# A two-layer graph network on one core: where the first convolution's sums are formed, the last two node updates, and the places of the second convolution's rows

### What is the reference?

```python
h = relu(layernorm(x))
msg  = relu(concat(h[src], edge_attr) @ W_msg + b_msg)          # one message per edge
mean = segment_sum(msg, dst) / max(segment_sum(1, dst), 1)
u = layernorm(concat(h, mean) @ W_upd + b_upd) * gamma + beta
x = x + relu(u + h)
h = relu(layernorm(x))
# two graph convolutions; a self loop is added to every node
conv(v, W, b) = D^-1/2 (A + I) D^-1/2 (v @ W) + b               # A[dst, src] counts edges
h = relu(conv(h, W1, b1))                                       # 16 features
x = x + conv(h, W2, b2)                                         # 128 features
```

### What does the change do?

Every quad of source tiles is read back from DRAM by columns inside the main loop, one quad per four iterations. Three iterations then form its products with all target rows known by then (`sum_batch`, two batches of up to ten rows in each), and VectorE adds them to `conv` (`read_batch`, `add_batch`). This covers quads 0 to 9. The last nine source tiles are done behind the loop (`add_last`). The last two tiles are updated side by side (`end_updates`). The second convolution takes whole rows of 49 blocks in place of two triangles, through 18 places in buffers that come free one after another (`load_row`). Four tiles are turned at once and multiplied with a block-diagonal `W2` that has the bias as one more row. The loop is written out in full, and ScalarE's copies of `hT` and `aggT` (`h_now`, `sum_now`) go away.

```diff
         def over_iterations(eng, emit):
-            for k in range(4):
+            for k in range(NT):
                 emit(k, k % 2, k // 2)
-            with eng.Fori(2, NT // 2) as i:
-                emit(i * 2, 0, i)
-                emit(i * 2 + 1, 1, i)
-            emit(NT - 1, 0, NT // 2)
...
+        batches = {}
+        for quad in range(LAST_QUAD):
+            rows = rows_of(quad)
+            for j in range(3):
+                lo, hi = rows * j // 3, rows * (j + 1) // 3
+                mid = min(lo + COLS, hi)
+                for n, d0, d1 in ((6, lo, mid), (7, mid, hi)):
+                    if d1 > d0:
+                        batches[quad * QT + QT + 4 + j, n] = (len(batches), quad, d0, d1)
...
             # SyncE
                         load_edges(k + 1, c)
+                        if c == 1 and k % QT == QT - 1 and k > QT:
+                            load_columns(k // QT - 1)
...
+                def load_columns(quad):
+                    rows = rows_of(quad)
+                    wait_stored(rows)
+                    at_least(sp, cols_done, batches_until(quad * QT + QT + 3))
+                    sp.dma_start(in_spare[:, 0:rows * QT * P].bitcast(U8).rearrange("p (d n) -> p d n", d=rows),
+                                 adjacency[0:rows, :, quad * QT * P:(quad + 1) * QT * P].rearrange("d p n -> p d n"))\
+                      .then_inc(columns_in, 16)
...
+                def load_row(t):
+                    u = t % SLOTS_2
+                    if t == 2:
+                        sp.wait_ge(joined, (NT - 1) * NG + LG)
+                    if t == 7:
+                        sp.wait_ge(half_done, NT * WINDOWS)
+                    if t == 8:
+                        sp.wait_ge(scattered, (NT - 1) * NG + LG)
+                    if t == 9:
+                        sp.wait_ge(late_pe, 2)
+                    if t == 10:
+                        sp.wait_ge(spare_used, 1)
+                    if t == 14:
+                        sp.wait_ge(finals, len(final_banks))
+                    if t >= SLOTS_2:
+                        sp.wait_ge(sums_done, step_of_tile[t - SLOTS_2] + 1)
+                    sp.dma_start(slots[u].bitcast(U8), adjacency[t:t + 1, :, :].rearrange("a p n -> (a p) n"))\
+                      .then_inc(row_in[u], 16)
...
             # VectorE
+                def read_batch(at):
+                    b, quad, d0, d1 = batches[at]
+                    dve.wait_ge(cols_done, b + 1)
+                    at_least(dve, cols_added, b - 1)
+                    dve.tensor_reduce(col_sums[:, b % 2, 0:d1 - d0, :], by_part(upd, d1 - d0), AX.X, ALU.add)\
+                       .then_inc(cols_read, 1)
+                def add_batch(at):
+                    b, quad, d0, d1 = batches[at]
+                    dve.wait_ge(cols_read, b + 1)
+                    at_least(dve, cols_added, b)
+                    dve.wait_ge(z_added, d1)
+                    dve.tensor_tensor(conv[:, d0:d1, :], conv[:, d0:d1, :], col_sums[:, b % 2, 0:d1 - d0, :], ALU.add)\
+                       .then_inc(cols_added, 1)
+                def column_batches(k, n, j):
+                    if (n, j) == (7, 3):
+                        read_batch((k, 6))
+                    if (n, j) == (0, 1):
+                        add_batch((k - 1, 6))
+                    if (n, j) == (0, 3):
+                        read_batch((k - 1, 7))
+                    if (n, j) == (1, 2):
+                        add_batch((k - 1, 7))
...
+                def first_rows(b):          # five batches of up to ten tiles
+                    dve.wait_ge(finals, b + 1)
+                    row_step(dve.tensor_reduce(row, by_part(final_banks[b], tiles), AX.X, ALU.add))
+                    row_step(dve.tensor_tensor(row, row, wide(dinv[:, nodes], HID), ALU.mult))
+                    row_step(dve.tensor_tensor(row, row, conv[:, nodes, :], ALU.add))
+                    row_step(dve.scalar_tensor_tensor(z, row, 0.0, wide(dinv[:, nodes], HID), ALU.max, ALU.mult))
+                    row_step(dve.tensor_copy(to[:, :, 0, :], z))
+                    row_step(dve.tensor_tensor(row, z, to[:, :, 0, :], ALU.subtract))
+                    row_step(dve.tensor_copy(to[:, :, 1, :], row))
+                    row_step(dve.tensor_tensor(row, row, to[:, :, 1, :], ALU.subtract))
+                    row_step(dve.tensor_copy(to[:, :, 2, :], row))
+                    dve.sem_inc(rows_split, 1)
...
+                row_step = Chain(dve, row_steps)
+                end_updates()
+                for b in range(len(final_banks)):
+                    first_rows(b)
+                find_miss()
+                for s in range(len(STEPS)):
+                    second_rows(s)
+                    if s:
+                        add_rows(s - 1)
...
             # TensorE
                         degree(k, q, n)
                         update(k, n)
+                        sum_batch(k, n)
                         if ahead:
                             join(*ahead)
+                def sum_batch(k, n):
+                    b, quad, d0, d1 = batches[k, n]
+                    pe.wait_ge(columns_in, 16 * (quad + 1))
+                    if n == 6:
+                        pe.wait_ge(*step_of(u_dve, U_DVE, k - 2, 6))
+                    at_least(pe, cols_read, b)
+                    for d in range(d0, d1):
+                        sources = range(max(quad * QT, d - BAND + 1), quad * QT + QT)
+                        for a in sources:
+                            at = d * QT + a - quad * QT
+                            last = pe.matmul(upd[:, (d - d0) * SPLIT:(d - d0 + 1) * SPLIT], in_spare[:, at * P:at * P + P],
+                                             parts[0][:, a, 0:SPLIT], start=a == sources[0], stop=a == sources[-1])
+                    last.then_inc(cols_done, 1)
...
+                def row_sums(s):
+                    first, tiles = STEPS[s]
+                    at_least(pe, sums_read, s - 2)
+                    for t in range(tiles):
+                        if t == tiles // 2:
+                            turn_rows(s - 1)
+                        if first + t < NT - 2:
+                            pe.wait_ge(row_in[(first + t) % SLOTS_2], 16 * ((first + t) // SLOTS_2 + 1))
+                        for a in range(NT):
+                            last = pe.matmul(sum_banks[s % 3][:, t * SPLIT:(t + 1) * SPLIT], row_block(first + t, a),
+                                             parts[1][:, a, :], start=a == 0, stop=a == NT - 1)
+                    last.then_inc(sums_done, 1)
+                    multiply_rows(s - 1)
...
-                for k in range(NT, NT + 3):
-                    for n in range(NG):
-                        degree(k, k % 2, n)
-                        update(k, n)
...
-                upper_sums(0)
-                for s in range(1, len(STEPS)):
-                    upper_sums(s)
-                    upper_rows(s)
-                for s in range(len(STEPS)):
-                    lower_rows(s)
-                turn_rows(len(STEPS) - 1)
-                multiply(len(STEPS) - 1)
+                end_updates()               # last two tiles, add_last over sources 40 to 48
+                first_sums()                # second convolution's first eight rows, as first_rows gives its sources
+                turn_rows(0)
+                multiply_rows(0)
+                for s in range(AHEAD, len(STEPS)):
+                    row_sums(s)
+                turn_rows(len(STEPS) - 1)
+                multiply_rows(len(STEPS) - 1)
```

More of the change, by code:

```diff
@@ L275, in window_base_of @@
             return node_base[:, bass.ds(m, 1)]
[L278 to L307, removed]
+        assert NT - FULL == 1 and QUADS * QT == FULL and BAND <= QT
@@ new lines, in batches_until, with last_block @@
+        def batches_until(k):
+            return sum(b <= k for b, _ in batches)
+        LATE = NT - LAST_QUAD * QT - QT
+        in_h = hT[:, :, :].rearrange("p n f -> p (n f)").bitcast(FP8)
+        in_sums = aggT[:, :].bitcast(FP8)
+        H_ROWS = (NT - 2) * P * 4 // (LATE * P)
+        SUM_ROWS = NT - 2 - H_ROWS
+        def last_block(d, a):
+            if d >= NT - 2:
+                return cells[:, d % 2, :, :, :].rearrange("p a w d -> p a (w d)")[:, a, :]
+            if a < NT - LATE:
+                at = d * QT + a - LAST_QUAD * QT
+                return in_spare[:, at * P:at * P + P]
+            room, row = (in_h, d) if d < H_ROWS else (in_sums, d - H_ROWS)
+            at = row * LATE + a - (NT - LATE)
+            return room[:, at * P:at * P + P]
@@ new lines, in gnn_kernel, with final_rows @@
+        final_banks = [bank[0], bank[1], bank[2], bank[6], bank[7]]
+        assert len(final_banks) * COLS >= NT > (len(final_banks) - 1) * COLS
+        def final_rows(b):
+            return range(b * COLS, min(b * COLS + COLS, NT))
+        ROW = NT * P
+        in_work = work[:, :].bitcast(FP8)
```

(133 more changed lines are left out.)

414 lines of the change are left out of this document (212 added, 202 removed).

### Where does the old version spend its time?

The page is one execution under the profiler, slowest core; times in us unless marked ns, Lnnn a source line. Parts: engine busy times, 40 slices in busy tenths (PEclk is TensorE's granted clock), DMA queues, the critical chain, the costliest instruction groups (busy, mean ns, idle before and its releaser), DMA issues. The chain is left out here.

```text
span 2273.8 us, 61342 instructions
## 1 busy us (share of the span) xinstructions
PE 1894.9 (83%) x16345; PEld 1436.4 (63%) x16345; DVE 1505.2 (66%) x7448; ACT 1041.9 (46%) x2435; POOL 1536.1 (68%) x1587
## 2 busy tenths in 40 slices
PE   4599888888888888888988888889888898875787
PEld 3277666666666666666666666666666666664776
DVE  5587666766766767677677676667767677665424
ACT  4065554545554455454554544545554455443001
POOL 1777777777777777777777777777777777770001
PEclk9799999999999999999999999999999999996887
DMA  6344444444444444444444444444444444453763
GB/s 189 102 146 136 130 117 133 127 127 130 115 134 120 134 129 116 134 121 132 129 116 135 120 132 124 122 134 120 123 129 127 129 124 125 124 157 123 285 250 136
DMA packets 240728, 309.20 MB, mean 136 GB/s; under 512 B 157187, under 2 KB 173824, under 8 KB 240313
## 3 DMA queue, kind: packets, MB, share of 16 engines
q1 hardware_dynamic: 188098, 200.22, 28.8%
q0 software_dynamic: 51008, 105.73, 17.6%
q10 hardware_dynamic: 1332, 0.48, 0.1%
HBM read 258.92 MB, written 47.35 MB: 135 GB/s over the span
## 5 line engine op out<-in xcount | busy, mean ns | idle before, releaser
L411 POOL DMA_INDIRECT work<-y_table,src_rows x1563 | 1519.1, 972 | 524.8 <-issue 462.7
L580 DVE TENSOR_SCALAR cell_hot<-cell_key,cell_of 128x392 bf16<-128x392 f16 x2352 | 651.7, 330 | 49.5 <-issue 41.1
L925 PE MATMUL bank<-work,wu_cat 128*128 128x512 f32 (+1 forms) x782 | 469.4, 684 | 239.9 <-DMA work<-y_table,src_rows 239.2
L807 ACT ACTIVATE cells<-cell_banks 128x784 fp8e4<-128x784 f32 x392 | 322.7, 823 | 610.4 <-PE cell_banks L934 610.4
L917 PEld LDWEIGHTS bank<-wm_bot,work 128*128 128x128 f32 x3126 | 449.2, 208 | 207.6 <-issue 207.6
L934 PE MATMUL cell_banks<-cell_hot,low_hot 128*128 128x392 bf16 x2352 | 484.0, 341 | 42.6 <-DVE low_hot L583 41.8
L583 DVE TENSOR_SCALAR low_hot<-iota_b,keys 128x128 bf16<-128x128 bf16 x2352 | 488.0, 277 | 0.0
L917 PE MATMUL bank<-wm_bot,work 128*128 128x128 f32 x3126 | 447.8, 291 | 0.0
L947 PEld LDWEIGHTS bank<-hot,msgs 128*128 128x128 f32 x3126 | 404.2, 194 | 33.9 <-DVE aggT L594 6.6
L793 ACT ACTIVATE msgs<-bank 128x512 f32<-128x512 f32 x391 | 233.3, 597 | 417.1 <-PE bank L925 416.6
L947 PE MATMUL bank<-hot,msgs 128*128 128x48 f32 x3126 | 391.7, 269 | 0.2 <-DVE aggT L594 0.2
(11 more groups left out here) (177 smaller groups left out, 1264.5 us busy)
## 6 DMA issues: line engine op xcount, KB each, us to landing
work<-in_edges_T SPq DMA_DIRECT2D x196, 512.0 KB, 4.7
adjacency<-cells SPq DMA_DIRECT2D x48, 784.0 KB
work<-y_table,src_rows POOLq DMA_INDIRECT x1563
keys<-fields SPq DMA_DIRECT2D x784, 4.5 KB
y_table<-work SPq DMA_DIRECT2D x7, 448.0 KB, 6.2
spare<-adjacency SPq DMA_DIRECT2D x1, 3136.0 KB, 11.5
work<-adjacency SPq DMA_DIRECT2D x1, 3072.0 KB, 11.9
out_nodes<-cells POOLq DMA_DIRECT2D x12, 256.0 KB, 2.6
```

Of the source, the lines that this page charges most:

```text
L411: pool.indirect_dma_start(gathered[n][:, t, :], None, y_table[:, :], bass.IndirectOffsetOnAxis(ap=src_rows[:, q, n * GT + t:n * GT + t + 1 ...
L580: dve.tensor_scalar(cell_hot[:, w % HB, t, :], cell_key[:, :], cell_of[:, q, w, t:t + 1], None, ALU.is_equal)
L807: act.activation(cells[:, q, :, 2 * p:2 * p + 2, :].rearrange("p a w d -> p w a d"), pair.rearrange("p w (a d) -> p w a d", d=SUB), ACT.Co ...
L925: pe.matmul(pm[n % 2][:, 0:c * D], ident, gathered[n][:, 0:c, :].rearrange("p t f -> p (t f)"), start=False, stop=True).then_inc(joined, 1)
```

### How long did it take before?

| | before |
|---|---|
| time, median of 3 runs (lowest to highest) | 2277.82 us (2275.16 to 2278.1) |
| the profiled execution: its time, its span | 2275.58 us, 2273.8 us |
| busy share PE, PEld, DVE, ACT, POOL | 83%, 63%, 66%, 46%, 68% |
| POOL in 40 slices, tenths | 7 in slices 2 to 36, then 0 |
| DMA, mean over the span | 136 GB/s (309.20 MB) |
| gathers (line 411, POOL) | 1563, 972 ns each, 524.8 us idle before them, of it 462.7 issue |
| joins (line 925, PE) | 782 records, 469.4 us busy, 239.9 us idle before them, of it 239.2 for the gathers |

### Did it help?

The kernel now needs 2.7% less time.

| | before | after |
|---|---|---|
| time, median (lowest to highest), 4 runs each | 2277.85 us (2275.16 to 2278.1) | 2217.03 us (2213.74 to 2217.97) |
| profiled execution: time, span | 2275.58, 2273.8 us | 2217.97, 2216.3 us |
| DMA, mean over the span | 136 GB/s (309.20 MB) | 147 GB/s (326.03 MB) |
| gathers on GpSimd | 1563, 972 ns | 1563, 975 ns |

The ratio of the times is 0.9733 (95% interval 0.972 to 0.9745). The forecast was 2216 us.

A forecast was written before the change was run, and what follows sets the result against it. It took the loop as paced by GpSimd, its length kept: 2062 + 24 (drain) + 22 (first rows) + 5 (miss count, first turn) + 79 (rows) + 11 (turns, products) = 2203 us, plus a 13 us end: 2216 us, range 2194 to 2246 us.

The forecast's parts named there:

- The loop is paced by GpSimd and keeps its length: Main loop: GpSimd issues 40 gathers in 50 us; 900 added pairs cost at most 2.1 us per 40 us iteration, within TensorE's slack.
- The last half (the last product of the adjacency counts) is multiplied near 2062 us: End of the main loop: with the loop's length kept, the last half is multiplied near 2062 us.
- the drain of the last updates: Behind the loop: the last updates become one side-by-side chain of about 24 us, estimated from durations of single operations.
- 22 us for five batches of first rows: After the drain: five batches, a chain of nine VectorE steps each, with TensorE waiting, 22 us.
- 5 us for the miss count and the first turn: After the batches of first rows: miss count and first turn add 5 us.
- 41 rows of 49 pairs at 39 ns, 79 us: Second convolution's row sums behind the loop: 41 rows of 49 pairs at 39 ns a pair take 79 us.
- The rows arrive ahead of their use: Row loads: 0.80 MB each in 2.5 us at 327 GB/s, so 47 rows from 2062 us are in by 2180 us.
- Four turns and four products become one and one: Second convolution, per quad: turns and products (0.31 and 0.33 us each) fall to about 1 us; eleven take 11 us.
- The end takes 13 us after the last sums: End of the span: the old end took 16 us, store included; the new, smaller last step takes 13 us.

### Why was the prediction right, and which steps in it were not?

**The main cause.** The change gains because adjacency products of the first convolution leave the path behind the loop for TensorE's waits in a loop that GpSimd paces. Such a product of 48 columns with its weight load is a pair here. With the column sums and their loads left out of the loop the kernel took 2217.21 us against 2217.03 us with them, so the loop takes them for nothing, within some 7 us. With the sums left out and 900 such pairs put behind the loop it took 2242.94 us, 25.7 us more than with the sums left out alone (its five runs lay between 2232.71 and 2246.78 us). That is 25.7 us of the gain of 60.8 us, measured. Another 322 pairs (420 for the last nine source tiles, less the 98 that need the last two) now stand in the drain, while VectorE works on the last two tiles. At the measured 29 ns a pair they are worth 9 us, which is an estimate.

**Point by point.**

- *The loop is paced by GpSimd and keeps its length.* Right. GpSimd issued 40 gathers in 50 us before and after. In the traces the last gather ended between 2045.8 and 2059.3 us, the two runs without column sums among them; the 5 us between before and after lies within that.
- *The last half (the last product of the adjacency counts) is multiplied near 2062 us, and the drain of the last updates, up to the last tile's `z`, shrinks to about 24 us.* The effect was right and the moments were not. Already before, the last half ended at 2066.5 us, which I had read too early; after, it ended at 2070.6 us. From there to `z` it took 27.4 us before and 18.0 us after. From the last gather the saving is 10.3 us. The errors cancelled: `z` was forecast for 2086 us and came at 2088.6 us.
- *22 us for five batches of first rows behind the drain, and 5 us for the miss count and the first turn.* Together 23.9 us (2088.6 to 2112.5 us), close to the 27 us forecast.
- *41 rows of 49 pairs at 39 ns, 79 us.* This step failed, although the sum came out: the row sums, with turns and products, took 86 us for a forecast of 90 us. The 39 ns (638 pairs in 25 us of the kernel before) had been read as TensorE's price of a pair. It was a mean of three things: pairs at 26 to 27 ns at the full clock, pairs at 37 ns in stretches at the lower one, and stops of 1 to 3.5 us that stand multiples of 256 records (instructions of TensorE in the trace) apart, at which the next 16,384-byte packet of instructions had not arrived in time. Two neighbouring stretches of the kernel before show the two levels (start:end, length, PE, PEld, DVE, ACT, POOL, granted clock, DMA share, GB/s):

```profile
2126.30:2129.70 3.40, 3.40 (x93) 3.40 (x88) 0.58 (x3) 0.00 (x0) 0.00 (x0) 0.50 1.04 430
...
2129.70:2143.40 13.70, 9.25 (x351) 8.97 (x348) 5.29 (x23) 0.00 (x0) 0.00 (x0) 1.00 0.77 294
```

In the kernel after, beside the row loads (395 GB/s), the row sums ran at 50 ns a product, and behind them at 31 ns with turns included. Loading a quarter of each row brought 2195.75 us, and the packets then landed 2.0 to 2.5 us after the start of the block before in place of 4.4 to 5.7 us. So the term belongs to the traffic beside the pairs: 21 to 24 us of it went with the bytes.

- *The rows arrive ahead of their use.* Right as to waiting: with products that wait for no row the kernel took 2217.76 us, no less. But "ahead of their use" does not make them free, since their traffic holds up the instruction stream.
- *Four turns and four products become one and one, from 2.5 us to about 1 us a quad.* Mis-sized at both ends. The 2.5 us added up the durations of single instructions (0.31 and 0.33 us), which overlap: in the kernel before, the turns and products of 13 quads kept TensorE busy for 26.3 us, 2.0 us a quad. In the kernel after it is 1.6 us (20.4 us for 13). With four of each put back the kernel's ratio to the kernel before was 0.975 against 0.9733, some 4 us in all and not clear of noise.
- *The end takes 13 us after the last sums.* It took 17.7 us, no less than before (16.2 us); a last step of two tiles is not a shorter chain.

That the time was met within about 1 us is in part luck. Against the forecast, `z` came 2.6 us late, the first rows with the miss count took 3.1 us less, the row sums 3.9 us less and the end 4.7 us more: the errors all but cancel.

The Trainium skill, on the page "Runtime: NRT & Kernel Launch", section "Instruction fetch mechanics", says that an engine's instructions are refilled in 16 KiB blocks of 256 by a DMA queue of the sequencer's own. The trace agrees: TensorE's stops are 256 records apart or a multiple of it, and the packets have 16,384 bytes. The same section calls the cost of crossing such a boundary mostly hidden. Here it is with the rows loaded to a quarter (0.6 us of stops between 2112 and 2200 us); beside the full row loads it is not (14.5 us), and the measurement decides.

**What adds up.** Between z and the last sums 53.7 us went. By the two traces TensorE was busy there for 131.4 us before and 85.4 us after, and stood still for 32.3 and 24.6 us (columns as above):

```profile
2093.90:2257.60 163.70, 131.37 (x3850) 125.88 (x3850) 63.10 (x234) 6.34 (x12) 7.45 (x10) 0.84 0.61 228
```

```profile
2088.60:2198.60 110.00, 85.41 (x2536) 75.36 (x2537) 33.72 (x102) 3.15 (x12) 8.37 (x11) 0.91 0.73 283
```

So 46.0 us are work that TensorE no longer does there, and 7.7 us are idle time; the stops at the blocks of instructions alone fell from 26.8 to 17.4 us, and other waits took part of that back. Of the work, 5.8 us are turns and products; putting them back cost some 4 us. The other 40 us or so belong to 1,222 pairs (3,721 before, 2,499 after). For 900 of them the run that put them back shows 24.2 us of work, 26 us of the stage with their stops; for the other 322 the 9 us are an estimate. That leaves some 7 us, of which no run tells the place. A candidate that was not tried is the clock: on the mean of the stage it was granted at 0.84 before and 0.91 after, but at 1.00 from 2075 to 2125 us of the run that put the pairs back, so a pair may have cost more in the kernel before.

The 18 places matter little: with 10 of them the ratio to the kernel before was 0.9746 against 0.9733, some 3 us and not clear of noise. The side-by-side update of the last two tiles was not undone in a run; its 10.3 us stand on the traces alone. Nor was the reading of whole rows in place of two triangles tried by itself.

### What carries over to other kernels?

Work moved into another engine's waits is free only where the pacing engine is really another: leaving the work out shows it, and changed nothing here. A pace read from a stage (pairs in 25 us) holds that stage's traffic and clock, and is not the price of the instruction; look at a run of pairs with no gap in it, and at what stands in the gaps. Where TensorE streams short instructions beside heavy row loads, count its instruction fetches with the traffic: fewer bytes brought 21 us here; fewer instructions were not tried.

### What did the runs show of the hardware?

- Stops without a releaser ("issue") of 1.2 to 3.5 us fell on records of TensorE 256 (or a multiple) apart beside 357 to 418 GB/s, and shrank to 0.6 us in sum beside 128 GB/s. An instruction packet landed 1.2 to 1.6 us before the end of each of six.
- The packets of these six blocks landed 4.4 to 5.7 us after TensorE had begun the block before. With a quarter of each row it was 2.0 to 2.5 us for the same blocks, less than the 3.4 us of a block of 128 pairs.
- The granted clock fell where the stops were: it was 0.84 on the mean of 2112.5 to 2172.5 us, where TensorE stood still again and again, against 1.00 in the kernel with a quarter of each row, where it hardly did. Of the two levels (1.2 and 2.4 GHz) that means the lower one for a part of the stretch. It fell at 2136.8, 2150.5 and 2167.5 us, and the three longest stops ended at 2137.5, 2150.1 and 2169.0 us. No run parts the stops from the traffic, so it is not shown that the stops alone lower it.
- Thirteen quads' fp32 products took 16.3 us as one of 512 columns each, and 16.9 us as four of 128: the price went by columns.
- The end of the gathers differed by 10.3 us between the traces of the two kernels without column sums in the loop (2045.8 and 2056.1 us), and by up to 8.9 us between the five with them (2050.4 to 2059.3 us), one execution each.
